# Retention and ternary-weight FFN on one core: another way to prepare the weights, smaller rotation tables, another order of first loads

## The edit

- Down has a staging area of its own for three of its four parts; the fourth goes where up was staged. It is summed and prepared in the last early step and in steps 0 to 2 of the main loop, no longer before step 0. The `x2` ring has 6 slots, not 8.
- For all three matrices VectorE does one rounding in place (`tensor_scalar`, times the inverse scale, plus the magic number), and ScalarE then takes `Sign` of the rounded value less the magic number and writes bf16. Narrowing and clipping on VectorE are gone. Two of up's four sums are VectorE's.
- A table entry is stored once for each pair and read twice by a stride of 0. The final add of a rotation is two instructions, a subtract and an add, each on every second element.
- Order of the first loads: the first part of gate comes ahead of the first tables.
- The early work is written out (`prepare`) instead of a loop of early steps.

```diff
-        tab = sb("tab", [P, 4, CH, H])
+        tab = sb("tab", [P, 4, CH, H // 2])
+        stage_down = sb("stage_down", [P, 3 * INNER])
-        x2 = sb("x2", [P, 8, H])
+        x2 = sb("x2", [P, X2, H])
...
             load_x(first[0])
-            load_ctx_and_tables(first[0])
+            load_ctx(first[0])
+            load_weight(GATE, (0,))
+            load_tables_of(first[0])
+            load_weight(GATE, (1,))
+            load_x(first[1])
             sp.dma_start(causal_sb[:, :, :], causal.rearrange("p (b n) -> p b n", b=2)).then_inc(causal_loaded, 16)
-            load_weight(GATE, (0,))
-            load_x(first[1])
-            load_weight(GATE, (1, 2, 3))
-            load_ctx_and_tables(first[1])
+            load_weight(GATE, (2, 3))
+            load_ctx(first[1])
+            load_tables_of(first[1])
+            load_weight(UP, (0, 1))
             load_x(first[2])
-            load_weight(UP, range(WPARTS))
-            load_ctx_and_tables(first[2])
+            load_ctx(first[2])
+            load_tables_of(first[2])
+            load_weight(UP, (2, 3))
+            load_weight(DOWN, range(WPARTS - 1))
...
             def rotate(n, src, dst, tmp, cos, sin, products, rotated):
                 pairs = lambda a: a.rearrange("p (i two) -> p i two", two=2)
-                c = n.chunk()
-                g.tensor_tensor(dst, src, tab[:, cos, c, :], ALU.mult).then_inc(products, 1)
-                g.tensor_tensor(pairs(tmp), pairs(src)[:, :, ::-1], pairs(tab[:, sin, c, :]),
-                                ALU.mult).then_inc(products, 1)
+                each = lambda t: tab[:, t, n.chunk(), :].rearrange("p (i one) -> p i one", one=1).to_broadcast([P, H // 2, 2])
+                g.tensor_tensor(pairs(dst), pairs(src), each(cos), ALU.mult).then_inc(products, 1)
+                g.tensor_tensor(pairs(tmp), pairs(src), each(sin), ALU.mult).then_inc(products, 1)
                 wait(pool, products, n.times(2, 2))
-                g.tensor_tensor(dst, dst, tmp, ALU.add).then_inc(rotated, 1)
+                g.tensor_tensor(pairs(dst)[:, :, 0], pairs(dst)[:, :, 0], pairs(tmp)[:, :, 1], ALU.subtract).then_inc(rotated, 1)
+                g.tensor_tensor(pairs(dst)[:, :, 1], pairs(dst)[:, :, 1], pairs(tmp)[:, :, 0], ALU.add).then_inc(rotated, 1)
...
+            def sign_weight(m, q):
+
+                act.wait_ge(w_rounded, m * WPARTS + q + 1)
+                a.activation(weights[m][2][:, q * WCOL:(q + 1) * WCOL], staged(m, q), ACT.Sign,
+                             bias=negmagic[:, :]).then_inc(w_ready, 1)
+
+            def prepare():
+                act.wait_ge(consts_set, 7)
+                a.activation(silu_tried[:, :], eps[:, :], ACT.Silu)
+                for q in (0, 1):
+                    sum_weight(GATE, q)
+                copy_qk(Tile(0))
+                for q in (2, 3):
+                    sum_weight(GATE, q)
+                copy_attn(Tile(0))
+                for q in range(WPARTS):
+                    sign_weight(GATE, q)
+                copy_qk(Tile(1))
+                for q in (2, 3):
+                    sum_weight(UP, q)
+                copy_attn(Tile(1))
+                sign_weight(UP, 0)
+                convert_x(Tile(0))
+                copy_qk(Tile(2))
+                for q in (1, 2, 3):
+                    sign_weight(UP, q)
+                copy_attn(Tile(2))
+                convert_x(Tile(1))
+                sum_weight(DOWN, 0)
+                copy_qk(Tile(3))
...
# ScalarE, in step():
+                if s.k == 0:
+                    sum_weight(DOWN, 1)          # ahead of the second silu
+                if s.k == 2:
+                    sign_weight(DOWN, 2)
+                    sign_weight(DOWN, 3)
...
+                if s.k == 0:
+                    sum_weight(DOWN, 2)          # behind convert_x, ahead of copy_qk
+                    sum_weight(DOWN, 3)
+                if s.k == 1:
+                    sign_weight(DOWN, 0)
+                    sign_weight(DOWN, 1)
...
# VectorE:
-                v.tensor_scalar(dst[:, cols], stage[:, cols], MAGIC, 1.0, ALU.subtract, ALU.min).then_inc(w_narrowed, 1)
-                v.tensor_scalar(dst[:, cols], dst[:, cols], -1.0, None, ALU.max).then_inc(w_ready, 1)
+            def round_weight(m, q):
+                dve.wait_ge(w_small, 4 * m + 4)
+                v.tensor_scalar(staged(m, q), staged(m, q), winv[:, m:m + 1], MAGIC,
+                                ALU.mult, ALU.add).then_inc(w_rounded, 1)
+            def sum_weight(m, q):                # UP, parts 0 and 1
+                dve.wait_ge(w_loaded[m][q], 16)
+                col = m * WPARTS + q
+                v.tensor_reduce(wsum[:, col:col + 1], staged(m, q), AX.X, ALU.add,
+                                apply_absolute_value=True).then_inc(w_summed_dve, 1)
...
# VectorE, in step():
+                if s.k == 1:
+                    scale_weight(DOWN)           # ahead of mask_scores
+                    scale_y(Tile(0))
...
+                if s.k == 1:
+                    round_weight(DOWN, 0)        # behind update_state
+                    round_weight(DOWN, 1)
...
+                if s.k == 1:
+                    round_weight(DOWN, 2)        # at the end of the step
+                    round_weight(DOWN, 3)
...
# TensorE, in step():
-                    pe.wait_ge(w_ready, WPARTS * DOWN)
-                    pe.wait_ge(w_small, 4 * DOWN + 1)
...
+                if s.k == 0:
+                    total_weight(DOWN, 2 * WPARTS + 2, 2)   # last in step 0
```

More of the change, by code:

```diff
@@ L32 @@
 WPARTS = 4
+X2 = 6
 class Tile:
@@ L69, in wait, with steps @@
     eng.wait_ge(sem, value)
-def steps(one):
-    for s in range(-LAG - 1, NT + 2):
+def steps(one, first=0):
+    for s in range(first, NT + 2):
         one(Tile(s))
@@ L213, in retention_bitffn_kernel, with staged @@
                    (w_up_t.rearrange("(k p) n -> p k n", p=P), stage_up[:, :], wu.rearrange(flat)),
-                   (w_down_t.rearrange("(k p) n -> p k n", p=P), ffn[:, :], wd.rearrange(flat))]
+                   (w_down_t.rearrange("(k p) n -> p k n", p=P), stage_down[:, :], wd.rearrange(flat))]
         WCOL = 4 * INNER // WPARTS
[L217 to L225, removed]
+        total_ps = [gu_ps[:, 0, 0:WPARTS], gu_ps[:, 0, 0:WPARTS], at_ps[:, 0, 0:WPARTS]]
+        summed_on_act = [(GATE, 0), (GATE, 1), (GATE, 2), (GATE, 3), (UP, 2), (UP, 3), (DOWN, 0), (DOWN, 1), (DOWN, 2), (DOWN, 3)]
+        def staged(m, q):
+            if m == DOWN and q == WPARTS - 1:
+                return stage_up[:, q * WCOL:(q + 1) * WCOL]
+            return weights[m][1][:, q * WCOL:(q + 1) * WCOL]
         block = ctx.enter_context(nc.Block())
@@ L250, in load_weight @@
             def load_weight(m, parts):
-                src, stage, _ = weights[m]
+                src = weights[m][0]
                 k, n = src.shape[1:]
                 for q in parts:
-                    if m == DOWN:
-                        sp.wait_ge(w_narrowed, GATE * WPARTS + q + 1)
-                    sp.dma_start(stage[:, q * WCOL:(q + 1) * WCOL].rearrange("p (k n) -> p k n", n=n),
+                    if m == DOWN and q == WPARTS - 1:
+                        sp.wait_ge(w_ready, WPARTS * (UP + 1))
+                    sp.dma_start(staged(m, q).rearrange("p (k n) -> p k n", n=n),
                                  src[:, q * k // WPARTS:(q + 1) * k // WPARTS, :]).then_inc(w_loaded[m][q], 16)
@@ L293, in _ @@
             load_x(first[0])
-            load_ctx_and_tables(first[0])
+            load_ctx(first[0])
[3 more added lines that the diff above has]
+            load_x(first[1])
             sp.dma_start(causal_sb[:, :, :], causal.rearrange("p (b n) -> p b n", b=2)).then_inc(causal_loaded, 16)
-            load_weight(GATE, (0,))
-            load_x(first[1])
-            load_weight(GATE, (1, 2, 3))
-            load_ctx_and_tables(first[1])
+            load_weight(GATE, (2, 3))
+            load_ctx(first[1])
+            load_tables_of(first[1])
+            load_weight(UP, (0, 1))
             load_x(first[2])
-            load_weight(UP, range(WPARTS))
-            load_ctx_and_tables(first[2])
+            load_ctx(first[2])
+            load_tables_of(first[2])
+            load_weight(UP, (2, 3))
+            load_weight(DOWN, range(WPARTS - 1))
             load_x(first[3])
-            load_weight(DOWN, range(WPARTS))
-            load_ctx_and_tables(first[3])
-            steps(step)
+            load_ctx(first[3])
+            load_tables_of(first[3])
+            steps(step, -LAG - 1)
             for slot in range(2):
@@ L462, in early_step @@
[L462 to L488, removed]
+                wait(act, w_summed, summed_on_act.index((m, q)))
@@ L646, in finish @@
                 v.scalar_tensor_tensor(out=yb[:, t.k % 2, :], in0=dn_ps, scalar=so[:, t.k % 4:t.k % 4 + 1],
-                                       in1=x2[:, t.k % 8, :], op0=ALU.mult, op1=ALU.add).then_inc(y_done, 1)
```

(121 more changed lines are left out.)

127 lines of the change are left out of this document (33 added, 94 removed).

## The computation

```python
def retention_forward(Q, K, V):                  # 16 heads of 32, S = 512
    q = _xpos(split(Q), downscale=False)         # x*cos + rot(x)*sin, rot on pairs
    k = _xpos(split(K), downscale=True)
    scores = einsum('bhsd,bhtd->bhst', q, k) * decay_mask
    return einsum('bhst,bhtd->bhsd', scores, v)

def _weight_quant(w):                            # one scale for the whole matrix
    scale = 1.0 / clip(mean(abs(w)), 1e-5)
    return clip(round(w * scale), -1.0, 1.0) / scale

def _act_quant(x):                               # one scale for each row
    scale = 127.0 / clip(max(abs(x), axis=-1), 1e-5)
    return clip(round(x * scale), -128.0, 127.0) / scale

# x: 16 x 512 x 512; w_gate, w_up: 2048 x 512; w_down: 512 x 2048; all float32
x = x + retention_forward(_layernorm(x), ctx, ctx)
h = _layernorm(x)
x = x + bitlinear(silu(bitlinear(h, w_gate)) * bitlinear(h, w_up), w_down)
```

## The kernel as it stood

| | before |
|---|---|
| median of three executions | 1018.01 us |
| the profiled execution, its own time | 1015.3 us |
| its span in the trace | 1013.5 us |
| TensorE matmul busy | 923.0 us (91%) |
| VectorE busy | 817.6 us (81%) |
| ScalarE busy | 677.5 us (67%) |
| GpSimd busy | 625.1 us (62%) |
| loads of tables, each of 8 | 512.0 KB, 10.4 us to landing |
| loads of the weights, each of 12 | 1024.0 KB |

### Profiler output for the unedited kernel

How to read it: one execution, slowest core, us unless ns; L and a number is a source line. 1 busy time by engine, 2 the same in 40 slices (tenths; PEclk the granted TensorE clock), 3 DMA queues, 4 the chain that set the end, 5 groups by cost and what they waited for, 6 DMA issues and landing times.

```text
span 1013.5 us, 35109 instructions
## 1 busy us (share of the span) xinstructions
PE 923.0 (91%) x14983; PEld 529.2 (52%) x15110; DVE 817.6 (81%) x1440; ACT 677.5 (67%) x670; POOL 625.1 (62%) x903
## 2 busy tenths in 40 slices
PE   2456999999999999999999999999999999999996
PEld 2333555555555555555555555555555555555542
DVE  4799888888888888788888888888888888888773
ACT  4796666766776677567657766776676667666753
POOL 3768667665766676567657656766676667666300
PEclk9999999999999999999999999999999999999999
DMA  9942354444444443444453355435543554454243
GB/s 346 381 114 53 80 117 90 91 110 109 95 93 111 113 90 93 113 95 90 107 113 90 90 115 106 97 88 116 96 104 92 116 95 102 94 117 64 60 83 83
DMA packets 211563, 111.86 MB, mean 110 GB/s; under 512 B 173392, under 2 KB 189776, under 8 KB 210384
## 3 DMA queue, kind: packets, MB, share of 16 engines
q1 hardware_dynamic: 211408, 109.61, 46.2%
HBM read 50.86 MB, written 16.78 MB: 67 GB/s over the span
## 4 chain that ended last, share of the span: by engine, by line
PE 86%; DVE 4%; issue 4%; DMA 2%; SPq 2%; POOL 1%; ACT 1%; DVEq 0%; POOLq 0%; ACTq 0%
PE gu_ps L903 21%; PE at_ps L929 21%; PE gu_ps L915 21%; PE at_ps L822 6%; PE at_ps L869 3%; PE at_ps L794 3%; PE at_ps L798 3%; PE at_ps L894 3%; PE at_ps L838 2%; PE at_ps L847 2%; DMA tab<-in_tables 2%; PE gu_ps L861 1%; SPq L257 1%; SPq L235 1%; DVE ffn L610 0%
## 5 line engine op out<-in xcount | busy, mean ns | idle before, releaser
L394 ACT ACTIVATE qkT<-at_ps 128x1024 f32<-128x1024 f32 x64 | 65.5, 1024 | 277.4 <-PE at_ps L798 277.4
L903 PE MATMUL gu_ps<-wgu,xqT 128*128 128x512 bf16 x1022 | 243.9, 382 | 2.9 <-ACT ffn L435 2.6
L915 PE MATMUL gu_ps<-wgu,xqT 128*128 128x512 bf16 x900 | 216.9, 381 | 26.0 <-issue 20.4
L929 PE MATMUL at_ps<-stage_up 128*128 128x512 bf16 x1023 | 231.4, 379 | 4.7 <-DMA stage_up<-ffn 3.7
L560 DVE TENSOR_TENSOR sm<-at_ps,causal_sb 128x1024 f32<-128x1024 f32 x128 | 150.7, 1219 | 67.6 <-PE at_ps L822 67.6
L610 DVE TENSOR_TENSOR ffn<-gu_ps,ffn 128x1024 f32<-128x1024 f32 x128 | 156.2, 1220 | 55.1 <-PE gu_ps L915 55.1
L337 POOL TENSOR_TENSOR ve<-mv,eps 128x1 f32<-128x1 f32 x64 | 15.3, 239 | 289.6 <-DVE mv L588 289.6
L903 PEld LDWEIGHTS gu_ps<-wgu,xqT 128*128 128x128 bf16 x1024 | 100.7, 98 | 111.6 <-ACT ffn L435 3.4
L929 PEld LDWEIGHTS at_ps<-stage_up 128*128 128x128 bf16 x1024 | 100.0, 98 | 112.7 <-DMA stage_up<-ffn 4.2
L616 DVE TENSOR_REDUCE pmax<-ffn 128x1 f32<-128x1024 f32 x128 | 155.3, 1214 | 2.3
L915 PEld LDWEIGHTS gu_ps<-wgu,xqT 128*128 128x128 bf16 x1024 | 90.8, 98 | 113.8 <-issue 18.5
(11 more groups left out here) (80 smaller groups left out, 1239.6 us busy)
## 6 DMA issues: line engine op xcount, KB each, us to landing
x_sb<-in_x SPq DMA_DIRECT2D x64, 256.0 KB, 2.7
out<-ffn SPq DMA_DIRECT2D x64, 256.0 KB, 2.5
c_sb<-in_ctx SPq DMA_DIRECT2D x64, 128.0 KB, 2.6
c_sb<-in_ctx SPq DMA_DIRECT2D x128, 64.0 KB, 2.4
tab<-in_tables SPq DMA_DIRECT2D x8, 512.0 KB, 10.4
ffn<-in_w_gate_t SPq DMA_DIRECT2D x4, 1024.0 KB, 11.0
stage_up<-in_w_up_t SPq DMA_DIRECT2D x4, 1024.0 KB, 15.4
ffn<-in_w_down_t SPq DMA_DIRECT2D x4, 1024.0 KB, 8.1
```

What stands on the lines that cost most here:

```text
L903: last = mm(gu_ps[:, 0, 512 * c:512 * (c + 1)], xqT[:, t.k % 4, k, :], wg[:, k, 1024 * half + 512 * c:1024 * half + 512 * (c + 1)], start= ...
L915: last = mm(gu_ps[:, 1, 512 * c:512 * (c + 1)], xqT[:, t.k % 4, k, :], wu[:, k, 1024 * half + 512 * c:1024 * half + 512 * (c + 1)], start= ...
L929: last = mm(dn_ps, hqT[:, t.k % 2, k, :], wd[:, k, :], start=(k == 0), stop=(k == KB - 1))
```

## On the chip

Change in run time: -0.55%.

| | before | after |
|---|---|---|
| median, six executions each | 1017.27 us | 1011.32 us |
| ratio, 95% interval | | 0.9945 [0.9934, 0.9956] |
| span of the profiled execution | 1013.5 us | 1010.7 us |
| TensorE at the transposes of tile 3 | 69.13 us | 64.63 us |
| TensorE at the gate of step 0 | 71.27 us | 66.39 us |

What follows compares the result with a forecast made beforehand. The prediction took nearly full VectorE and ScalarE, taking turns in one chain before step 0 while TensorE waits, as the bound. It summed 1018 - 12 + 3 = 1009, less 1 for clock, to 1008 us, range 1002 to 1014.

Steps and rivals of the forecast that it cites:

- Step 0 starts 12 us earlier: Before step 0: most of VectorE's 12 us saving shows, so step 0's gate starts near 59 us instead of 71.27.
- The tables' loads are halved, so the third tile's no longer come late: Loads before step 0: half-size rotation tables arrive in time for the third tile; no separate size given.
- Steps 0 to 2 give back 3 us: Steps 0 to 2: moved sums, roundings and signs overfill steps 0 and 1, partly absorbed by waits; 3 us lost.
- 1 us less for shorter low-clock stretches: At the start: TensorE spends less time at the low clock, 1 us off the total.
- a rounding of like size: VectorE before step 0: rounding replaces narrowing at about equal cost, within its forecast saving of 12 us.
- The rival, a rotation that costs every step 0.25 us: All 64 steps: GpSimd's strided halves and stride-0 reads delay VectorE or transposes, 16 us, giving 1024 us; slower had chance 0.04.

## Review

### Why the forecast had the direction and the range right, and its sum wrong

**The outcome and its cause.** The kernel went from 1017.27 to 1011.32 us, 5.95 us (ratio 0.9945), because the main loop starts earlier: the last transposes ahead of step 0, those of tile 3, came at 64.63 us instead of 69.13, and from there to the gate of step 3 both kernels take the same time (51.1 and 51.2 us). In the kernel before, ScalarE summed down from 57.90 to 66.2 us, then loaded Silu's table for 1.28 us and then copied the attention output of tile 2. TensorE's program had down's total and the transposes of that output ahead of the transposes of tile 3, so these came 2.8 us after GpSimd's rotation had ended at 66.32 us. In the kernel after this queue is gone, and the rotation itself ends at 64.57 us, 1.7 us earlier from the same start: VectorE no longer narrows and clips up beside it. This split is read from the two traces; no run put the queue back alone.

The place of down's sums and the deferral of down are two things. With all of down's preparation put back ahead of step 0 in the new kernel, but behind ScalarE's copy and the transposes of tile 3, these transposes stayed at 64.83 us. Step 0 then started at 70.66 us instead of 66.39, the gate of step 3 came 2.9 us later, and 2.6 us were lost (1014.03 us). So the deferral of down is worth 2.6 us, the largest share that one run isolates. The order of the first loads is the second: put back alone, it cost 1.9 us (1013.38 us, with intervals that overlap; in its trace the gate of step 3 is 2.5 us later). That leaves about 1.5 us of 5.95, no more than the width of the intervals, to all the rest: the new hand-off, the written-out order and the tables. The small tables alone, in the old kernel, gave nothing (ratio 1.0013 [0.9998, 1.0028]). Undone effects need not add up, and no kernel had the new rounding in the old order, so how the rest divides stays open.

**"Step 0 starts 12 us earlier."** This term failed: the gate of step 0 started 4.9 us earlier (66.39 for 71.27 us), and the transposes of tile 3 4.5 us. The forecast summed what ScalarE (16 us) and VectorE (12 us) would lose before step 0 and took most of VectorE's. Neither sum was right. Up to the transposes of tile 3, ScalarE's busy time fell from 46.97 to 36.41 us, which is the five sums; the other 6 us of the forecast were three roundings of down that ran from 69.50 us on already in the kernel before. VectorE's busy time did not fall, 47.20 to 47.76 us. The narrowing and clipping of down came after that point already (VectorE's saving, 46.41 to 38.75 us, lies in steps 0 to 2). The clips of gate and up (9.4 us) are gone, but the two sums of up (4.5 us) and statistics and residuals that used to come later filled their place.

More important, the start is not set by a sum alone. Along the early tiles runs a loop that each goes through in turn: VectorE's layer norm statistics, GpSimd's norm and rotation, the transposes, ScalarE's copy, the scores, VectorE's mask. In the kernel after, GpSimd idled 3.98 us ahead of tile 2 until VectorE's statistics came, and these stood behind two sums of up in VectorE's program. With only the statistics of tiles 2 and 3 moved ahead of that weight work, nothing added or removed, the transposes of tile 3 came 2.1 us earlier and the kernel took 1009.13 us.

**"The tables' loads are halved, so the third tile's no longer come late."** Half right. The rotation of tile 2 no longer waits for its tables (it did until 38.6 us before). But it starts at 39.13 us instead of 38.73, since the wait became one for VectorE's statistics. The rotation of tile 1 started 2.2 us earlier (20.95 for 23.18 us) and ended later (32.58 for 30.84 us), because GpSimd and VectorE held each other up.

**That hold-up** is visible in durations. While VectorE rounded gate, GpSimd's half adds took 1.70 and 1.82 us, where they take 0.85 in the main loop. VectorE's roundings of gate took 1.73 us in the mean, and two roundings of up for which GpSimd was idle took 1.2 us each. The eight instructions of a rotation of k and q take 8.0 us by their clean durations (twice 1.16 + 1.16 + 0.85 + 0.85) and took 11.6 us for tile 1. The Trainium skill, "SBUF — State Buffer", section "SBUF: two separate sides", says that GpSimd and certain VectorE operations take one pair of ports by an exclusive lock, for the whole instruction, and that the loser blocks. The trace agrees in kind: both engines' instructions get longer when they meet, 0.85 to 1.70 us and 1.2 to 1.73 us as above.

**"Steps 0 to 2 give back 3 us."** Against the kernel before they gave back nearly nothing: 49.4 us from the gate of step 0 to that of step 3, and 49.1 before. That is not because the deferred work fits into slack. By itself it costs 7.8 us there: left out, the stretch from the transposes of tile 3 to the gate of step 3 took 43.3 us instead of 51.1, and the kernel 1002.87 us. The kernel before spent as long on the same stretch, with VectorE busy for 46.41 us of it (38.75 in the kernel after), down's narrowing and clips among them. The deferred work may have taken the place of these, but no run left them out, so this is not shown. The forecast compared these steps with three regular ones (44 us) and read 5 us of waits. Steps 0 and 1 have no down matmuls, of about 3.45 us each, so the waits were about 12 us.

**"1 us less for shorter low-clock stretches."** No run shows this term. The granted clock from the transposes of tile 3 to the gate of step 3 was 0.93 before and 1.00 after, and the stretch took the same time. With the statistics moved early it was 0.93 as well, and the stretch took 50.9 us.

**The rounding swap was costed as "a rounding of like size" for a narrowing, and its direction was not considered.** With gate and up prepared in the old way inside the new kernel it took 1025.35 us, 14 us more than with the new way and 8 us more than the kernel before. ScalarE's rounding came first there, and VectorE, whose program also holds the statistics, waited 11.0 us for it; in the kernel after VectorE works first and waits for none of it. VectorE also had eight clips more. Moving the statistics early brought back 4.6 of these 14 us (1020.9 us); the rest is the waits and the clips together, not told apart. The old kernel had hidden those waits by narrowing two parts of each matrix a step later; up to 70 us its VectorE waited 0.2 us for ScalarE's roundings.

**The rival, a rotation that costs every step 0.25 us,** did not come about. The four instructions that rotate q (or k) take 4.02 us instead of the 3.83 us of the old three in the regular stretch, GpSimd is busy 10.16 of 15 us there, and a step takes 14.73 us in both kernels. With the small tables and the split add alone the old kernel was no slower than before (1017.66 us).

**The sum.** The forecast had 12 - 3 + 1 = 10 us; the traces have 4.9 - 0.3 = 4.6 us by step 3, and the timed runs 5.95 us with an interval of 4.5 to 6.7 us. The direction and the place, ahead of step 0, were right. The size was not: 7 us too much at the start and nearly 3 us too much given back cancelled in part. 1011.3 us lay inside the range of 1002 to 1014 by that luck and by the width of the range, which made room for a loop that the sum did not see.

### What to carry to other kernels

Where several engines prepare something beside a serial loop, look for the engine whose program holds both, and put the loop's instructions ahead of the bulk work; the order alone was worth 1.8 us here. When one engine hands work to another, let the engine that sits in the loop go first, so that it never waits for the other: in the opposite direction it waited 11.0 us, and with the eight clips that go with it the kernel was 14 us slower. Read a warm-up from its own landmarks (which tile's transposes moved, and what released them) rather than from busy sums.

### What the runs showed of the hardware

- The last down of the program runs at a different clock from one traced execution to the next. TensorE idles 3 to 3.7 us ahead of it, until the transposed rows land, and then its 16 matmuls take 3.63 us (before), 5.31 (after) or 6.51 us (the kernel before with small tables), at a mean granted clock of 1.00, 0.68 and 0.55 (1.00 is the 2.4 GHz level, 0.50 the 1.2 GHz level). The idle stretch alone does not decide it: it was 3.67 us before and 3.68 with small tables. In the traced execution after:

```profile
1002.02 5.31 PE L959 MATMUL at_ps<-stage_up 128*128 128x512 bf16 x16 [2.97 <-DMA stage_up<-ffn]
```

- This alone moves an execution by up to 3 us, half of the effect studied, and by 1.7 us between the two traces compared here.
- On GpSimd an add of 256 elements at a stride of 2 took 0.85 us, and one of 512 contiguous elements 1.27 us, so two halves cost a third more than the whole, 0.43 us. A multiply by a table read with a stride of 0 took 1.16 us against 1.27 for the full table; two of them pay half of it back.
- Loading Silu's table first, ahead of the sums and signs, needed one table load of 1.28 us in the whole program, where the order of sums first and silu later had needed two. The second of those stood at 66.19 us, between down's sums and the copy that TensorE waited for.
